# Mixture of experts: answers scattered to token order tile by tile, instead of stored by slot and gathered at the end

**Trace summary.** One profiled execution on the slowest core, in us unless ns is written; L12 is line 12 of the kernel. 1 busy time (PEld: TensorE's weight loads), 2 busy tenths in 40 slices (PEclk: granted clock), 3 DMA queues, 4 the chain that ended last, 5 costly groups with the idle time before them and its releaser, 6 DMA issues. The chain is left out here.

```text
span 1126.6 us, 49513 instructions
## 1 busy us (share of the span) xinstructions
PE 990.7 (88%) x17689; PEld 739.6 (66%) x17690; DVE 862.0 (77%) x5541; ACT 616.3 (55%) x2238; POOL 234.7 (21%) x706
## 2 busy tenths in 40 slices
PE   5676549998089999999999999999999999999972
PEld 3555315555057777777777777777777777777751
DVE  4886644444358888888888888888888888888877
ACT  4353113333036666666666666666666666666640
POOL 3443243444511111111111111111111111111111
PEclk8897659999579999999999999999999999999995
DMA  8700411111100000000000000000000000000000
GB/s 289 233 1 1 152 44 29 36 36 32 40 1 1 0 0 0 0 0 0 0 0 0 0 0 0 0 0 0 0 0 0 0 0 0 0 0 0 0 1 19
DMA packets 25440, 25.79 MB, mean 23 GB/s; under 512 B 2365, under 2 KB 18506, under 8 KB 25162
## 3 DMA queue, kind: packets, MB, share of 16 engines
q1 hardware_dynamic: 24394, 23.43, 6.6%
q0 software_dynamic: 1024, 2.10, 0.6%
HBM read 19.88 MB, written 5.64 MB: 23 GB/s over the span
## 5 line engine op out<-in xcount | busy, mean ns | idle before, releaser
L1274 PE MATMUL pair<-enc_gate,ident_bf 128*128 128x384 bf16 x1536 | 296.0, 330 | 0.0
L1248 PE MATMUL pair<-prob,enc_gate 128*128 128x12 bf16 x9216 | 269.5, 173 | 0.0
L1248 PEld LDWEIGHTS pair<-prob,enc_gate 128*128 128x128 bf16 x9216 | 251.0, 96 | 0.0
L1274 PEld LDWEIGHTS pair<-enc_gate,ident_bf 128*128 128x128 bf16 x1536 | 129.6, 98 | 117.9 <-issue 51.9
L1288 ACT ACTIVATE bent<-enc_pre,hp 128x128 f32<-128x128 f32 x512 | 177.5, 394 | 8.4
L1205 POOL TENSOR_TENSOR neg_h<-state,halves 128x4 f32<-128x4 f32 x256 | 50.8, 198 | 629.9 <-DVE state L1390 629.9
L1311 DVE TENSOR_TENSOR prob<-prob 128x16 f32<-128x16 f32 x512 | 89.7, 175 | 85.0 <-ACT prob L1303 76.2
L1323 DVE TENSOR_TENSOR_SCAN arg<-steps,pair 128x24 f32<-128x24 f32 x768 | 127.5, 194 | 8.9
L1303 ACT ACTIVATE prob<-masked,neg_max 128x16 f32<-128x16 f32 x256 | 78.7, 308 | 70.2 <-DVE masked L1382 70.1
L1335 DVE TENSOR_TENSOR args<-enc_pre,hp 128x256 f32<-128x256 f32 x256 | 109.0, 426 | 4.0 <-ACT hp L1285 2.6
L1298 ACT ACTIVATE mix_terms<-new_arg 128x4 f32<-128x4 f32 x256 | 52.9, 207 | 106.8 <-DVE new_arg L1374 106.8
(11 more groups left out here) (238 smaller groups left out, 1716.0 us busy)
## 6 DMA issues: line engine op xcount, KB each, us to landing
W_sb<-in_L_ffn_W_dram SPq DMA_DIRECT2D x8, 1024.0 KB, 9.6
slots_in<-zeros SPq DMA_DIRECT2D x1, 1984.0 KB, 9.5
rows<-slots_in SPq DMA_DIRECT2D x31, 64.0 KB, 1.8
slots_out<-y_out SPq DMA_DIRECT2D x31, 64.0 KB, 1.6
moe_g<-in_L_ffn_gamma_dram SPq DMA_DIRECT2D x1, 1024.0 KB, 11.6
moe_b<-in_L_ffn_beta_dram SPq DMA_DIRECT2D x1, 1024.0 KB, 8.7
resid<-in_x_dram SPq DMA_DIRECT2D x1, 512.0 KB, 4.4
ctx_tok<-in_ctx_dram SPq DMA_DIRECT2D x1, 512.0 KB, 5.7
```

What stands on the lines that cost most here:

```text
L1248: last = e.matmul(to, enc_gate[:, g * CHUNKS + q, i, at:at + H], upper(prob[:, g, :, q, :]), start=False, stop=True, skip_group_check=True)
L1274: e.matmul(pair[2 + g][:, HALF + P:2 * HALF], ident_bf[:, :], enc_gate[:, n, 0, :], start=True, stop=True)
```

**Timings so far.**

| what | us |
|---|---|
| median of 3 runs (lowest, highest) | 1126.54 (1125.34, 1159.03) |
| the profiled execution's own time | 1128.26 |
| its span | 1126.6 |
| busy in the span: TensorE, VectorE, ScalarE, GpSimd | 990.7, 862.0, 616.3, 234.7 |
| 180 to 285 us (expert stage): TensorE, VectorE, ScalarE, GpSimd busy of 105.0 | 93.97, 49.25, 37.11, 42.30 |
| 285 to 312 us (gathers): TensorE, VectorE, ScalarE, GpSimd busy of 27.0 | 0.00, 8.28, 0.00, 17.16 |
| granted TensorE clock, 180 to 285 us, and 285 to 312 us | 0.98, 0.50 |

**Task.**

```python
def _L0_ffn_ref(x, Wr, br, W1, W3, W2, gamma, beta):      # E = 16 experts, K = 2 chosen per token
    xf = x.reshape(-1, d)                                  # 1024 tokens x 128
    probs = softmax(xf @ Wr + br)
    vals, idx = top_k(probs, K)
    w = vals / vals.sum(axis=-1, keepdims=True)
    ...                                                    # combine[token, expert] = w or 0
    for ei in range(e):
        h = silu(xf @ W1[ei]) * (xf @ W3[ei])
        y = layernorm(h @ W2[ei]) * gamma[ei] + beta[ei]
        out = out + combine[:, ei:ei + 1] * y
x = x + _L0_ffn_ref(_layernorm(x), ...)
```

**Patch.** The slot row in DRAM becomes one word longer. It carries the row of a token-ordered tensor `y_tok` to which the answer of this slot belongs (row `k*1024 + token`; slots that no token uses get rows of their own beyond the first 2048). The tokens are copied to `sent`, one copy for each choice, with that row number beside them, and scattered from there. The expert stage loads all row numbers to `answer`, and GpSimd, its loop over the tiles now written out 31 times, sends each tile's answer to `y_tok` by an indirect transfer. The end of the stage has plain loads from `y_tok`.

```diff
-        slots_in = nc.dram_tensor("slots_in", [SLOTS, H], F32)
-        slots_out = nc.dram_tensor("slots_out", [SLOTS, H], F32)
+        SLOT_W = H + 1
+        slots_in = nc.dram_tensor("slots_in", [SLOTS, SLOT_W], F32)
+        y_tok = nc.dram_tensor("y_tok", [TOPK * BS + SLOTS, H], F32)
...
 # routing stage, SyncE
-                e.wait_ge(s_ones, 1)
-                e.dma_start(slots_in.ap().rearrange("(t p) h -> p t h", p=P),
+                e.wait_ge(s_ones, 2)
+                slot_rows = slots_in.ap().rearrange("(t p) h -> p t h", p=P)
+                e.dma_start(slot_rows[:, :, H:SLOT_W], unused[:, :].rearrange("p (t o) -> p t o", o=1).bitcast(F32),
+                            allow_slow_non_contiguous=True).then_inc(s_zeroed, 16)
+                e.dma_start(slot_rows[:, :, 0:H],
                             zeros[:, :].rearrange("p (o h) -> p o h", o=1).broadcast_to([P, SLOT_TILES, H])
                             ).then_inc(s_zeroed, 16)
...
 # routing stage, GpSimd
+                e.iota(unused[:, :], pattern=[[P, SLOT_TILES]], base=TOPK * BS, channel_multiplier=1).then_inc(s_ones, 1)
...
+                e.iota(target[:, :], pattern=[[P, TOPK * B]], base=0, channel_multiplier=1).then_inc(s_target, 1)
...
-                e.wait_ge(s_zeroed, 16)
+                e.wait_ge(s_zeroed, 32)
                 e.wait_ge(s_slot, 1)
+                e.wait_ge(s_sent, TOPK + 1)
                 for k in range(TOPK):
                     for b in range(B):
                         e.indirect_dma_start(slots_in.ap(), bass.IndirectOffsetOnAxis(ap=slot[:, k, b:b + 1], axis=0),
-                                             normed[:, b, :], None).then_inc(s_scattered, 16)
+                                             sent[:, k, b, :], None).then_inc(s_scattered, 16)
...
 # routing stage, ScalarE
+                for k in range(TOPK):
+                    e.activation(sent[:, k, :, 0:H], normed[:, :, :], ACT.Copy).then_inc(s_sent, 1)
...
 # routing stage, VectorE, between the normalisation and the logits
+                e.wait_ge(s_target, 1)
+                e.tensor_copy(sent[:, :, :, H].bitcast(I32).rearrange("p k b -> p (k b)"), target[:, :]).then_inc(s_sent, 1)
...
 # expert stage, SyncE
-                def store(t, u):
-                    e.wait_ge(s_y_out, t + 1)
-                    e.dma_start(dst[:, bass.ds(t, 1), :], y_out[:, u:u + 1, :]).then_inc(s_stored[u], 16)
...
                 for u in range(RING):
                     load(u, u)
+                e.dma_start(answer[:, :].rearrange("p (t o) -> p t o", o=1),
+                            src[:, :, H:SLOT_W], allow_slow_non_contiguous=True).then_inc(s_answer, 16)
                 with e.Fori(0, SLOT_TILES // RING - 1) as ring:
                     t = e.snap(ring * RING)
                     for u in range(RING):
                         load(t + (u + RING), u)
-                        store(t + u, u)
...
+                for u in range(RING):
+                    e.wait_ge(s_stored[u], 16 * len(range(u, SLOT_TILES, RING)))
+                told = y_tok.ap()[0:TOPK * BS, :].rearrange("(k b p) h -> p k b h", k=TOPK, p=P)
+                for q in range(B // 2):
+                    for k in range(TOPK):
+                        e.dma_start(gathered[:, k, 2 * q:2 * q + 2, :], told[:, k, 2 * q:2 * q + 2, :]
+                                    ).then_inc(s_gathered[q], 16)
...
 # expert stage, GpSimd
+                e.wait_ge(s_answer, 16)
...
                     e.tensor_tensor(y_out[:, u, :], y_mul[:, v, :],
                                     moe_b[:, bass.ds(ex, 1), :].rearrange("p e h -> p (e h)"), ALU.add).then_inc(s_y_out, 1)
-                tiles(e, step)
-                for u in range(RING):
-                    e.wait_ge(s_stored[u], 16 * len(range(u, SLOT_TILES, RING)))
-                for b in range(B):
-                    for k in range(TOPK):
-                        e.indirect_dma_start(gathered[:, k, b, :], None, slots_out.ap(),
-                                             bass.IndirectOffsetOnAxis(ap=slot[:, k, b:b + 1], axis=0)
-                                             ).then_inc(s_gathered[b // 2], 16)
+                    e.wait_ge(s_y_out, tile(1))
+                    t = tile(0)
+                    e.indirect_dma_start(y_tok.ap(),
+                                         bass.IndirectOffsetOnAxis(ap=answer[:, t:t + 1].bitcast(I32), axis=0),
+                                         y_out[:, u, :], None).then_inc(s_stored[u], 16)
+                for t in range(SLOT_TILES):
+                    step(lambda n, t=t: t + n, t % RING)
```

More of the change, by code:

```diff
@@ L511, in build_block @@
             zeros = sbb("zeros", [P, H])
+            unused = sbb("unused", [P, SLOT_TILES], I32)
+            sent = sbb("sent", [P, TOPK, B, SLOT_W])
+            target = sbb("target", [P, TOPK * B], I32)
             logits = sbb("logits", [P, B, E])
@@ L549, in build_block @@
             s_ones = sem("s_ones")
+            s_sent = sem("s_sent")
+            s_target = sem("s_target")
             xnT_ps, logit_ps, rank_ps, count_ps = pair[0], pair[1], pair[2], pair[3]
@@ L757, in sbe @@
                 return mem_e.enter_context(nc.sbuf_tensor(name, shape, dt))
-            rows = sbe("rows", [P, RING, H])
+            rows = sbe("rows", [P, RING, SLOT_W])
+            answer = sbe("answer", [P, SLOT_TILES])
             rowsT = sbe("rowsT", [P, 2, P])
@@ L789, in build_block @@
             s_y_out = sem("s_y_out")
+            s_answer = sem("s_answer")
             s_stored = [sem(f"s_stored{u}") for u in range(RING)]
@@ L826, in _ @@
                 src = slots_in.ap().rearrange("(t p) h -> p t h", p=P)
-                dst = slots_out.ap().rearrange("(t p) h -> p t h", p=P)
                 def load(t, u):
@@ L844, in _ @@
                         load(t + (u + RING), u)
-                        store(t + u, u)
[L846 to L849, removed]
+                for t in range(WHOLE, SLOT_TILES):
+                    load(t, t % RING)
+                for u in range(RING):
[5 more added lines that the diff above has]
+                                    ).then_inc(s_gathered[q], 16)
             @block.tensor
@@ L858, in turn_rows @@
                     wait(e, s_rowsT, tile(0))
-                    e.transpose(rowT_ps, rows[:, u, :], ident[:, :]).then_inc(s_rowsT_ps, 1)
+                    e.transpose(rowT_ps, rows[:, u, 0:H], ident[:, :]).then_inc(s_rowsT_ps, 1)
                 def expert_of(t):
@@ L974, in _ @@
                 for q in range(B // 2):
-                    e.wait_ge(s_gathered[q], 16 * TOPK * 2)
+                    e.wait_ge(s_gathered[q], 16 * TOPK)
                     for k in range(TOPK):
```

**Forecast.** TensorE sets the expert stage's pace before; GpSimd was to become the limit. Sum: 1126.5 - 15 (tail) + 15 (tile loop) + 3 (zeros), about 1130 us, 8 times in 10 between 1114 and 1146 us.

**Outcome.** The kernel needs nearly the same time, 0.26% less.

The changed kernel takes 1124.49 us (median of 14 runs, 1123.41 to 1127.11) against 1127.66 us for the kernel before over its 14 runs. The ratio is 0.9974 with a 95% interval of 0.9966 to 0.9982: 0.26% faster, about 3 us. (The 1159.03 us among the runs of before is a disturbed execution, which the ratio leaves out.) The profiled execution after took 1124.61 us, its span is 1122.9 us.

The account below looks back on a forecast made before the run.

Parts of the forecast that it names:

- within 2%: Whole kernel: time within 2% of the kernel before, chance 0.85; faster by over 2% 0.05, slower by over 2% 0.10.
- GpSimd overtakes TensorE as the limit: Expert stage, loop over tiles: GpSimd's serial loop of 4.0 us a tile exceeds TensorE's 3.53 us.
- The loop takes 4.0 us, a loss of 15 us: Expert stage, each tile: 2.45 us for four steps, scatter 0.95, remainder some 0.6; 30 times about 0.5 us lost.
- Its first part, 2.45 us for the four steps: Expert stage, one tile: power, VectorE's normalisation, product and sum, from 280.32 to 282.77 us.
- its own wait, its issue and the register load some 0.6 us: Expert stage, one tile: what the scatter adds to GpSimd's loop beyond its own 0.95 us.
- The tail shrinks by 15 us: Expert stage, behind the last answer: 25.8 us become about 11 us without the 16 indirect gathers.
- The loads' 5.5 us: Tail of the expert stage: eight plain loads issued one after the other, some 5.5 us until the last has landed.
- The zeros land later and cost 3 us: Before the expert stage: zeros land near 137 to 140 us instead of 127; 0 to 5 us lost, taken as 3.
- The rival, that the scatter hides and the kernel takes 1114 us: Expert stage: scatter fits GpSimd's idle time, tile stays at 3.53 us, tail's gain remains; about 1114 us, no separate chance given.

**Why the prediction was wrong.**

The forecast was 1130 us, slightly slower; measured were 1124.49 us, 0.26% faster. The range of 1114 to 1146 us holds the time, and "within 2%" was the likeliest case, but the sign was wrong: the loss in the loop over the tiles was taken as 15 us and measured as 9.1. The main cause of the measured outcome: the tail behind the last answer became 13.3 us shorter (25.8 to 12.5 us), and the ring of steps that pays for it, one tile after the other, became only 9.1 us longer over the stage, with 1.4 us more ahead of it. The kernel before with plain loads in place of the gathers and nothing else changed (it loads the answers by slot, so it leaves out bringing each to its token) took 1114.47 us, 13.6 us less than before; its tail was 14.5 us shorter: the gain is the tail's. The changed kernel with nothing altered but the place of the scatter in GpSimd's order, behind the power of the next tile, took 1119.85 us instead of 1124.49, and its expert stage 107.5 us instead of 115.7, with the same 31 scatters of 1.06 us: the loss is the scatter's place in the ring.

- **GpSimd overtakes TensorE as the limit, since power, normalisation, product, sum and scatter of a tile form one serial loop.** Right: in the trace after, each starts at most 0.30 us after the one before it has ended, and VectorE, which before waited for TensorE, waits for the power (1.98 us in one tile).
- **The loop takes 4.0 us, a loss of 15 us.** This is the step that failed, a term that was mis-sized. Its first part, 2.45 us for the four steps, held (208.47 to 210.95 is 2.48). The scatter took 1.06 us, not 0.95, which was the duration of a gather. The remainder, "its own wait, its issue and the register load some 0.6 us", for which no row was given, was 0.32: 0.29 us of waiting for the sum and 0.03 us to the next power. Between two gathers in a row before stand 0.30 us; behind the scatter, where another kind of instruction follows, they do not appear. The mean is 3.84 us a tile, the loss 30 times 0.30 us. The forecast of 15 us was 6 us too high, about as much as the whole miss: some 5 us by the 0.16 us too much in each tile, and 1 us by rounding 0.47 up to 0.5.
- **The tail shrinks by 15 us.** 13.3 were measured. The loads' 5.5 us, an estimate without a row, and then VectorE's last 1.8 us were added, 7.3 us in all; it took 9.7 us from the first load's issue. The first loads let VectorE start 2.9 us after that issue, and then it works through all four groups of sums without a pause, 6.8 us. The end is set by VectorE there, not by the last transfers. This is a smaller miss, in the other direction: by luck it takes back 1.7 of the 6 us.
- **The zeros land later and cost 3 us.** 1.4 us in the trace after; the zeros landed at 135.7 us, where the routing stage had begun 1.6 us earlier than in the trace before, so near 137.4 on its scale, inside the forecast's 137 to 140. Other kernels with the same code in this stage lost more against the 20.1 us of before: 3.6 us with only the place of the scatter altered, and 5.9 us where the kernel before had nothing but the longer slot rows and the load of the row numbers (1133.71 us). Why is open.
- **The rival, that the scatter hides and the kernel takes 1114 us.** It did not happen in the changed kernel, but it nearly does with the power placed ahead of the scatter: there the stage takes 0.9 us more than before.

Two terms of about equal size were subtracted from each other. An error of 0.16 us in one tile, taken 30 times, was more than the whole result.

**What to carry to other kernels.**

Work that moves from the end of a stage into its loop costs what it adds to the ring that sets the rhythm: here 0.3 us a tile for a scatter of 1.06 us. Write out the ring, with every wait, before and after, and look whether another order of the same steps takes the new one out of it. Here issuing what another engine waits for (the power) ahead of what nobody waits for (the scatter) gave back 8.2 of 9.1 us in the stage, without changing any work. And take the gap between two instructions from a row with the same pair: here 0.30 us stood between two gathers and 0.03 us between the scatter and the power.

**What was not expected of the hardware.**

The zeros that fill the slots, the same 1984 KB in as many pieces of 512 B, land after 9.5 us where the rows in DRAM are 128 words apart, after 11.6 us at 144 words (with pieces of 64 B ahead of them) and after 16.9 us at 129 words (19.9 to 22.1 us with single words ahead of them). One trace each shows it, three the last figure. A landing after 16.9 us is still hidden behind the routing, as the first scatter waits for the slots as well; of the 10.4 us more in the changed kernel 1.4 us show.

The same first stage took 114.5 to 116.2 us over the seven profiled executions, 114.6 us with only the tail changed and 116.2 us before. Its last matmuls (32 of them, fusWT) took 6.72 us before and 5.24 us after. They follow on a stretch in which TensorE works on four matmuls at a time with two waits of 1.8 to 2.3 us, and in both traces they begin at a granted clock of 0.50 (1.2 GHz) and run without a pause. After, the clock is 1.00 (2.4 GHz) from 111 us on; before, only from 114 us on. The kernel before with plain loads at the end has the early rise too, with 5.20 us for these matmuls. So a difference of 1.6 us between two traces need not come from the change.
